# The second router moved into the feed-forward stage of a macaron block, and M read into its weight memory

## What was changed

Router 2 is no longer a stage. Its work for span s-1 is done in `swiglu` during span s, in pieces bound to the step f, on the rows that still lie in `bt` (so x3 is stored, but not read back for this), and the last span's work follows the last product. Gate and up products have one PSUM buffer each instead of two, as have the SiLU output and the product; the router's transposes have one. The router's weights are padded to 32 columns for each of the four 128-row pieces, each piece's product goes to a strip of 32 partitions of its own, and the product back with `stack` adds the four. The power -0.5 is taken on GpSimd instead of ScalarE. The weights lie in one `arena`, chunk by chunk in the order of f; M of each expert is read over the chunks that the last span has done with. `swiglu` now clears its semaphores and passes a barrier at its end. Set-up, offsets and gates are computed as before.

```diff
...
-def swiglu(nc, h2T, norm_w, w_gate, w_up, w_down, base, out):
+def swiglu(nc, cst, arena, h2T, norm_w, w_gate, w_up, w_down, base, out, gate_w, gate, row_of, tile_tab, dispatched, m_store):
...
+    CHUNK_F = 2 * 2 * KC * P + 2 * D
+    with Phase(nc, "ff", recycle=True) as ph:
         sb, sem = ph.sb, ph.sem
-        wgu = [[sb(f"w{m}{hf}", [P, NF, KC, P], F32R) for hf in range(2)] for m in range(2)]
-        wd = [sb(f"wd{hf}", [P, NF, D], F32R) for hf in range(2)]
+        chunk = arena[:, 0:NF * CHUNK_F].rearrange("p (f c) -> p f c", f=NF)
+        wgu_v = chunk[:, :, 0:4 * KC * P].rearrange("p f (m h kc n) -> p m h f kc n", m=2, h=2, kc=KC)
+        wgu = [[wgu_v[:, m, hf] for hf in range(2)] for m in range(2)]
+        wd = [chunk[:, :, (4 * KC * P + hf * D):(4 * KC * P + (hf + 1) * D)] for hf in range(2)]
+        M = arena[:, 0:E * 2 * KC * D].rearrange("p (e q d) -> p e q d", e=E, q=2 * KC)
...
-        sg = [sb(f"sg{u}", [P, SPAN]) for u in range(2)]
-        act_f = [sb(f"act{u}", [P, SPAN]) for u in range(2)]
+        sg = sb("sg", [P, SPAN])
+        act_f = sb("act", [P, SPAN])
         aT = [[sb(f"aT{u}{hf}", [P, SPAN], F32R) for hf in range(2)] for u in range(2)]
-        ps_g = [ph.ps(f"ps_g{u}", [P, SPAN]) for u in range(2)]
-        ps_u = [ph.ps(f"ps_u{u}", [P, SPAN]) for u in range(2)]
+        ps_g, ps_u = ph.ps("ps_g", [P, SPAN]), ph.ps("ps_u", [P, SPAN])
         acc = [ph.ps(f"acc{t}", [P, D]) for t in range(TS)]
+        ps_T = ph.ps("ps_T", [P, KC, P])
+        ps_r = ph.ps("ps_r", [P, D])
...
+        xT = sb("xT", [P, KC, 2 * P])
+        lT = sb("lT", [P, 2 * P])
+        gwT = sb("gwT", [P, KC, HK])
...
+        zrow = act_f
+        gw = sg[0:E, :]
+        ps_lT, ps_l = ps_r[:, 0:2 * P], ps_r[:, 2 * P:2 * P + TS * E].rearrange("p (j e) -> p j e", e=E)
+        ps_c = ps_r[:, 2 * P + TS * E:2 * P + 3 * TS * E].rearrange("p (c j e) -> p c j e", c=2, e=E)
...
+                for s in range(NSP):
+                    u = s % 2
                     wait(sp, x_out[u], (s - u) * 8)
-                    sp.dma_start(bt[u][:], of(base_v, row)).then_inc(b_in[u], 16)
-                    if isinstance(s, int) and s == 0:
-                        return
-                    row = s - 1 if isinstance(s, int) else sp.snap(s - 1)
-                    wait(sp, added, s)
-                    sp.dma_start(of(out_v, row), bt[1 - u][:]).then_inc(x_out[1 - u], 16)
-                    if h_next:
-                        load_h(s + 1, 1 - u)
-                for s in range(NSP):
-                    body(s, s % 2, s < NSP - 1)
+                    wait(sp, gone[u], (s // 2) * 2 * TS * 16)
+                    sp.dma_start(bt[u][:], base_v[s]).then_inc(b_in[u], 16)
+                    if s > 0:
+                        sp.wait_ge(added, s)
+                        sp.dma_start(out_v[s - 1], bt[1 - u][:]).then_inc(x_out[1 - u], 16)
+                        if s < NSP - 1:
+                            load_h(s + 1, 1 - u)
+                done = (NSP - 1) * NF
+                last_chunk = [((e + 1) * 2 * KC * D - 1) // CHUNK_F for e in range(E)]
+
+                def fetch(e):
+                    sp.wait_ge(down_s, done + last_chunk[e] + 1)
+                    sp.dma_start(M[:, e].bitcast(F32), m_store[:, :, :, e, :].rearrange("p kc h d -> p (kc h) d")).then_inc(m_in, 16)
+                for e in range(E):
+                    if last_chunk[e] < NF - 1:
+                        fetch(e)
                 sp.wait_ge(added, NSP)
                 sp.dma_start(out_v[NSP - 1], bt[1][:]).then_inc(x_out[1], 16)
+                for e in range(E):
+                    if last_chunk[e] >= NF - 1:
+                        fetch(e)
+                sp.wait_ge(placed, NSP + 1)
+                sp.wait_ge(zero_s, 1)
+                for e in range(E):
+                    row = sp.snap(sp.value_load(pad_i[0:1, e:e + 1], min_val=0, max_val=(E - 1) * REGION + TOK))
+                    sp.dma_start(dispatched[bass.ds(row, P), :], zrow[:]).then_inc(pads, 16)
                 for u in range(2):
                     sp.wait_ge(x_out[u], 16 * NSP // 2)
+                sp.wait_ge(m_in, 16 * E)
+                sp.wait_ge(pads, 16 * E)
...
+                for r in range(NSP):
+                    u = r % 2
+                    pool.wait_ge(ve_s, r + 1)
+                    wait(pool, normed, r * TS)
+                    pool.tensor_tensor(rstd[:], ve[:], power[:], ALU.pow).then_inc(powed, 1)
+                    pool.wait_ge(placed, r + 1)
+                    for t in range(TS):
+                        for k in range(2):
+                            pool.indirect_dma_start(dispatched, bass.IndirectOffsetOnAxis(ap=sent[u][:, k, t:t + 1], axis=0),
+                                                    bt[u][:, t, :], None).then_inc(gone[u], 16)
+                for u in range(2):
+                    pool.wait_ge(gone[u], (NSP // 2) * 2 * TS * 16)
...
+                def take_turned(n):
+                    act.wait_ge(turned, n + 1)
+                    wait(act, multiplied, n // 2)
+                    act.copy(xT[:, :, n % 2 * P:(n % 2 + 1) * P], ps_T[:]).then_inc(copied, 1)
+
+                def take_logits(q):
+                    act.wait_ge(multiplied, q + 1)
+                    wait(act, scored, q)
+                    act.copy(lT[:], ps_lT).then_inc(taken, 1)
+
+                def route(r, f):
+                    if f in (3, 4, 5, 6):
+                        if f == 5:
+                            take_logits(r * NPAIR)
+                        take_turned(r * TS + f - 3)
+                    if f == 7:
+                        take_logits(r * NPAIR + 1)
+
+                for s in range(NSP):
...
+                        act.activation(sg[:], ps_g[:], ACT.Silu).then_inc(silu_s, 1)
...
+                        if s > 0:
+                            route(s - 1, f)
+                for f in range(3, 8):
+                    route(NSP - 1, f)
...
+                def take_stats(r):
+                    u = r % 2
+                    dve.wait_ge(added, r + 1)
+                    for t in range(TS):
+                        dve.bn_stats(bn[:, t, :], bt[u][:, t, :]).then_inc(bn_done, 1)
+                    dve.wait_ge(bn_done, (r + 1) * TS)
+                    for t in range(TS):
+                        dve.bn_aggr(mv[:, t, :], bn[:, t, :]).then_inc(aggr, 1)
+                    dve.wait_ge(aggr, (r + 1) * TS)
+                    dve.tensor_scalar(ve[:], mv[:, :, 1], LN_EPS, None, ALU.add).then_inc(ve_s, 1)
+
+                def norm(r):
+                    u = r % 2
+                    dve.wait_ge(powed, r + 1)
+                    st.chain(dve.tensor_tensor(near[:], rstd[:], rstd[:], ALU.mult))
+                    st.chain(dve.tensor_tensor(near[:], ve[:], near[:], ALU.mult))
+                    st.chain(dve.tensor_scalar(near[:], near[:], -0.5, 1.5, ALU.mult, ALU.add))
+                    st.chain(dve.tensor_tensor(rstd[:], rstd[:], near[:], ALU.mult))
+                    dve.wait_ge(x_out[u], (r // 2 + 1) * 16)
+                    for t in range(TS):
+                        dve.tensor_scalar(bt[u][:, t, :], bt[u][:, t, :], mv[:, t, 0:1], rstd[:, t:t + 1],
+                                          ALU.subtract, ALU.mult).then_inc(normed, 1)
...
+                def choose(r):
+                    tiles = slice(r * TS, (r + 1) * TS)
+                    dve.wait_ge(scored, (r + 1) * NPAIR)
+                    dve.tensor_scalar(lg[:], ps_l, 50.0, -50.0, ALU.min, ALU.max).then_inc(clipped, 1)
+                    dve.wait_ge(clipped, r + 1)
+                    for k in range(2):
+                        oh, hi = chosen[:, k, tiles, :], top[:, k, tiles]
+                        st.chain(dve.tensor_reduce(hi, lg[:], AX.X, ALU.max))
+                        st.chain(dve.tensor_tensor(cand[:], lg[:], bc(hi, 2, E), ALU.is_equal))
+                        st.chain(dve.tensor_tensor(cand[:], cand[:], rev[:], ALU.mult))
+                        st.chain(dve.tensor_reduce(best[:], cand[:], AX.X, ALU.max))
+                        st.chain(dve.tensor_tensor(oh, cand[:], bc(best[:], 2, E), ALU.is_equal))
+                        if k == 0:
+                            st.chain(dve.scalar_tensor_tensor(out=lg[:], in0=oh, scalar=-1000.0, in1=lg[:],
+                                                              op0=ALU.mult, op1=ALU.add))
+                    wait(dve, counted, r)
+                    dve.tensor_tensor(both[:], chosen[:, 0, tiles, :], chosen[:, 1, tiles, :], ALU.add).then_inc(chose, 1)
...
+                def place(r):
+                    u, tiles = r % 2, slice(r * TS, (r + 1) * TS)
+                    dve.wait_ge(counted, r + 1)
+                    st.chain(dve.tensor_copy(counts[:, :, 1:].rearrange("p e j -> p j e"), ps_c[:, 1]))
+                    flat = lambda t: t[:].rearrange("p e j -> p (e j)")
```

(206 more changed lines are left out.)

34 lines of the change are left out of this document (23 added, 11 removed).

## The computation

```python
h2 = rmsnorm(x, ffn_norm_w)
ffn = jax.nn.silu(h2 @ w_gate) * (h2 @ w_up) @ w_down        # hidden size 1408
return x + ffn
...
x = x + 0.5 * _L0_ffn_ref(_layernorm(x, axis=-1), gate_w, W, atoms, ...)
# in _L0_ffn_ref:
logits = jnp.clip(xt @ gate_w.T, -50.0, 50.0)                # 8 experts
top_w, top_idx = jax.lax.top_k(logits, TOP_K)                # TOP_K = 2
rw = jax.nn.softmax(top_w, axis=-1)
...
out = xt @ W.T + contrib.T     # the sparse part and W are one 512x512 matrix M per expert
```

## The kernel as it stood

| | |
|---|---|
| median of 3 runs | 2498.66 us (2498.64 to 2503.15) |
| the profiled execution's own time | 2497.91 us |
| its span | 2496.4 us |
| mean granted TensorE clock | 0.904 of full |
| TensorE matmul busy | 2000.6 us (80%) |
| VectorE, ScalarE, GpSimd busy | 1023.7, 662.6, 537.5 us |
| HBM read, written | 172.51 MB, 142.87 MB |

### Its profile

How to read it: one execution, slowest core, us unless ns; L and a number is a source line. 1 busy time by engine, 2 the same in 40 slices (tenths; PEclk the granted TensorE clock), 3 DMA queues, 4 the chain that set the end, 5 groups by cost and what they waited for, 6 DMA issues and landing times. The chain is left out here.

```text
span 2496.4 us, 35128 instructions
## 1 busy us (share of the span) xinstructions
PE 2000.6 (80%) x10825; PEld 1584.3 (63%) x10826; DVE 1023.7 (41%) x2123; ACT 662.6 (27%) x1265; POOL 537.5 (22%) x638
## 2 busy tenths in 40 slices
PE   6522599949999999999499999999999953699900
PEld 4311488837777777777378888888888731577800
DVE  5548422235666666666343112112121165122234
ACT  1223333333343333334242111111111121233300
POOL 0765111122333333332100000000000026100055
PEclk9666799968999999999799999999999977799955
DMA  5466577631222222222234011011010089566477
GB/s 190 103 223 216 167 251 249 232 135 47 77 76 77 81 78 76 76 82 61 84 114 148 1 68 68 1 67 67 0 67 17 2 324 372 157 201 196 165 228 222
DMA packets 175573, 316.27 MB, mean 127 GB/s; under 512 B 24699, under 2 KB 69948, under 8 KB 174284
## 3 DMA queue, kind: packets, MB, share of 16 engines
q1 hardware_dynamic: 143380, 225.11, 26.6%
q0 software_dynamic: 32128, 90.33, 11.5%
HBM read 172.51 MB, written 142.87 MB: 126 GB/s over the span
## 5 line engine op out<-in xcount | busy, mean ns | idle before, releaser
L796 PE MATMUL e_ps_y<-M,e_xT 128*128 x1728 | 434.7, 401 | 4.8 <-issue 2.5
L796 PEld LDWEIGHTS e_ps_y<-M,e_xT 128*128 128x128 f32 x1728 | 317.5, 189 | 69.1 <-issue 8.2
L796 PE MATMUL ff_ps_g<-ff_hh,ff_w 128*128 128x512 f32 x1056 | 262.9, 398 | 20.4 <-DMA ff_hh<-h2T 20.2
L887 DVE TENSOR_TENSOR e_xT<-e_ps_T,e_xT 128x512 fp32r<-128x512 f32 x144 | 99.6, 691 | 396.1 <-ACT e_xT L894 396.1
L796 PE MATMUL ff_acc<-ff_wd,ff_aT 128*128 128x512 f32 x1056 | 260.7, 396 | 0.0
L796 PE MATMUL ff_ps_u<-ff_hh,ff_w 128*128 128x512 f32 x1056 | 260.7, 395 | 0.0
L1700 DVE TENSOR_TENSOR ff_act<-ff_ps_u,ff_sg 128x512 f32<-128x512 f32 x88 | 60.9, 692 | 471.8 <-PE ff_ps_u L796 449.4
L796 PEld LDWEIGHTS ff_ps_g<-ff_hh,ff_w 128*128 128x128 f32 x1056 | 199.5, 189 | 69.8 <-DMA ff_hh<-h2T 20.6
L796 PEld LDWEIGHTS ff_acc<-ff_wd,ff_aT 128*128 128x128 f32 x1056 | 198.3, 188 | 48.2
L796 PEld LDWEIGHTS ff_ps_u<-ff_hh,ff_w 128*128 128x128 f32 x1056 | 198.0, 188 | 48.5
L459 POOL MEMSET r_eps<- 128x1 f32 x2 | 0.2, 98 | 831.3 <-POOLq L1593 771.7
(11 more groups left out here) (260 smaller groups left out, 2870.3 us busy)
## 6 DMA issues: line engine op xcount, KB each, us to landing
e_xt<-dispatched SPq DMA_DIRECT2D x144, 256.0 KB, 2.6
routed<-e_yt SPq DMA_DIRECT2D x144, 256.0 KB, 2.3
m_store<-M POOLq DMA_DIRECT2D x64, 256.0 KB, 2.8
h2T<-at_h2T SPq DMA_DIRECT2D x32, 512.0 KB, 3.5
ff_hh<-h2T SPq DMA_DIRECT2D x8, 2048.0 KB, 10.1
M<-m_store SPq DMA_DIRECT2D x4, 4096.0 KB, 24.9
table<-sp_zero SPq DMA_DIRECT2D x4, 2048.0 KB, 19.2
r_xn<-in_L_attn_x_dram SPq DMA_DIRECT2D x8, 1024.0 KB, 7.4
```

Source lines behind the costliest of these rows:

```text
L796: m = pe.matmul(out, lhs[a], rhs[b], start=first and n == 0, stop=last and n == 2)
L887: dve.tensor_tensor(xT[u][1][:], ps_T[u][:], xT[u][0][:].bitcast(F32), ALU.subtract).then_inc(low, 1)
```

## On the chip

Change in run time: -2.3%.

The changed kernel takes 2442.8 us (median of 4 runs, 2439.2 to 2444.9) against 2498.8 us before; the ratio is 0.977 (95% interval 0.9753 to 0.9787), 56 us less. The profiled execution was the fastest of them: 2439.24 us, span 2437.4 us.

| stretch (us) | before | after | difference |
|---|---|---|---|
| start to the first feed-forward product | 1251.2 | 1247.2 | -4.0 |
| first to last feed-forward product | 742.2 | 780.9 | +38.7 |
| last product to the experts' first transpose | 146.9 | 52.4 | -94.5 |
| from there to the end | 356.1 | 356.9 | +0.8 |

The account below looks back on a forecast made before the run. Feed-forward bound by TensorE, busy without a gap at full granted clock, then waiting 147 us for the router. Sum: 2498.7 - 95 (gap) + 45 (routing in the stream) + 1 (set-up) = 2450 us; range 2434 to 2468 us.

Parts of the forecast that it names:

- The gap of 147 us goes but for the last span's routing: Between the last feed-forward product and the experts' first transpose: five estimated links, 52 us, stay and 95 us go.
- The reads of M and the reload of x3 leave this path too: Between feed-forward and experts: both transfers no longer lie on the path; no separate size given.
- Routing in the stream costs 54 us serial, 20 less if the strips overlap; 45 taken: TensorE work added to seven of eight feed-forward spans: 54 us, about 20 less if logit products overlap; 45 us taken.
- the serial sum: Seven eighths of old router's transposes 19.1, logit products 33.3, products back 4.7 and counting about 5 us: 54 us.
- Single buffers and in-order waits hold TensorE nowhere: In the feed-forward, single gate and up buffers hold TensorE nowhere, each being emptied during another product; VectorE's pieces fit.
- The way to a slower kernel that the prediction named: In-order waits stall TensorE 2 us at each of 77 routing steps, 154 us, ending about 2600 us; slower: chance 0.05.
- One or two us for the set-up: Set-up adds one or two us; 1 us stands in the sum.
- the stream's term: Routing's TensorE work added to the feed-forward's stream of products, taken as 45 us.

## Afterwards

### Why the prediction was right

The main cause: the kernel before let the feed-forward's and the experts' products stand 147 us apart, and the change leaves 52.4 us of that, since only the last span's 4 of 32 tiles are routed behind the last product. The rest of the routing now runs under the products and lengthens them by 38.7 us. 94.5 less 38.7 is 56 us, which is what the medians differ by (2498.8 and 2442.8 us).

- *The gap of 147 us goes but for the last span's routing: 95 us go, 52 stay.* Right as a sum (94.5 and 52.4), and the sum owes something to luck, as its terms missed in both directions: sum to normalising 11.8 us instead of 8, since the rows are overwritten in place and wait 3.6 us for their store; transposes and logit products 10.9 instead of 13; ranking and counting 6.0 instead of 8; scatters 9.2 instead of 10; last scatter to the first transpose 14.5 instead of 12.8, with the padding rows written beside the last scatters.
- *What set the old gap's length.* The prediction read the gap and did not say. It was neither the bandwidth nor the scatters alone. With M's 16 MB read taken out of the old kernel it took 2498.0 us beside 2497.8, though the DMA share of the router's first 39 us fell from 0.95 to 0.42. With half of the 64 scatters left out the gap fell from 146.9 to 126.2 us; those 21 us are the scatters' backlog behind the last positions. Up to there the chain of loads, transposes and ranking set the pace, with 105 us from the last product to the last positions in both kernels.
- *The reads of M and the reload of x3 leave this path too.* Half right. The reload had been on it: the first statistics came 13.2 us behind the last product, now 2.6. M's read had cost nothing before, so nothing was won by taking it off; no price had been set on it. Its early place pays only in the new kernel, whose tail is short: with all eight reads put behind the last span's store the tail took 66.2 us instead of 52.4, and the kernel 2458.0 us, where the kernel before took 2495.3 on the same chip. One half of the change has its worth because of the other. It is not free either: the last two reads run beside the store of x3, which lands after 8.6 us instead of 5.4, and that makes most of the 3.6 us wait above.
- *Routing in the stream costs 54 us serial, 20 less if the strips overlap; 45 taken.* The mechanism was right and the middle was the wrong choice. With the four logit products in one strip the routing costs 7.7 us a span, 53.7 in seven; with four strips 4.5, or 31.6. The term should have been the overlapping one, 22 us below serial. Its parts missed too: by the lengths of the steps the logit products cost 10 us where 29 stood in the serial sum, the transposes 11 instead of 17, the products back 6.5 instead of 4, counting 3.6 instead of 4.4. The Trainium skill, "TensorE: Matmul & The Clock Gate", in "Part 3: Packing small matmuls — row/col tiling", says that small products placed on different 32-wide tiles of the array run at the same time; the pair's products agree, 0.64 us on four strips against 1.91 us on one.
- *Single buffers and in-order waits hold TensorE nowhere.* Right for every wait of the program: between 1340 and 2023 us TensorE waited for no other engine, on none of the 49 steps that carry its routing work. (The way to a slower kernel that the prediction named, 2 us of waiting at each of 77 steps, did not come about; 77 is the number of all steps of seven spans.) The cost that was missed is the loop itself, 7.1 us, for which the sum had no term. TensorE's loop body grew by the routing of two spans, and after the third product of the loop's second and third pass TensorE stood still for 2.3 us with nothing to wait for, the second time followed by products at a granted clock of 0.55. With the loop written out both are gone and the stream takes 773.7 us instead of 780.9. The Trainium skill, "Runtime: NRT & Kernel Launch", in "Instruction fetch mechanics", says that a taken branch to a target outside the sequencer's instruction window forces a fetch before execution goes on. The written-out loop agrees with that; that the longer body is what puts the target outside, no run here separates, though the shorter body of before had no such step.
- *One or two us for the set-up.* Not seen: from the feed-forward's first load to its first product it is 12.6 us, against 13.8 before.

The total of 2442.8 against 2450 forecast is thus mainly the stream's term: 38.7 instead of 45, 13 us too much for the routing and 7 us too little for the loop. That these two offset each other in part was luck. The set-up that was not seen is 1 us more.

### What to carry to other kernels

Where one engine is full and a latency-bound stage follows it, put the stage's work into the full engine's stream in pieces: the price is the pieces' own time on that engine (4.5 us a span here), the gain is the whole stage but for its last portion. Price the portion that stays as a chain, link by link, with the store that an in-place update must wait for, and what else is being read beside that store. The DMA engines were 0.95 busy in the old stage and did not bind it: take the traffic out and look, and look again after the change, when a read that was free can become the last thing to end. When a loop body grows, compare the first steps of its passes in the trace; writing out TensorE's loop removed 7 us of the stream here.

### What the runs showed of the hardware

- Four products of 128 rows by 32 columns over 256 columns of data, in four strips of PSUM partitions, took 0.64 us together and 1.91 us in one strip.
- While GpSimd zeroed 32,768 elements a partition (27.5 us), a VectorE operation on 4 elements took 16.75 us instead of 0.17. The Trainium skill, "SBUF — State Buffer", in "SBUF: two separate sides", says that GpSimd shares a pair of ports with VectorE under an exclusive lock, held for a whole instruction, which a VectorE operation wants in a two-port mode, or with two SBUF inputs while GpSimd reads SBUF. The stall's end, within 0.1 us of the zeroing's, agrees, and so does that VectorE's statistics and two-input operations ran beside the zeroing in their usual time (2.47 us for four tiles, 0.13 and 0.16 us). The stall's length, over what was left of four zeroing instructions, says that the waiting engine was not let in between them.
- GpSimd's power on 128x4 took 1.04 us, against 0.3 and 0.2 us for ScalarE's logarithm and exponential in the old router; it is hidden in the stream and shows in the tail only.
- A store of 1 MB landed 5.4 us after its issue with M's reads behind it, and 8.6 us after it beside two reads of 2 MB, issued 5.3 us before it and 0.4 us after it.
- The start of the feed-forward varied by 10 us between executions of kernels that do the same up to there (first product from 1242.8 to 1252.5 us, and by 9 us on one chip), which is why stages are compared by their own lengths.
